# Four-head sets, inputs in three 64-row parts and scattered expert outputs in a one-core vision tower

## The chip, the core and the metric

The kernel runs on one core of a Trainium2 chip. The core has five engines with a queue of their own each: TensorE (PE in the profile, its weight loads PEld), VectorE (DVE), ScalarE (ACT), GpSimd (POOL) and SyncE (SP), which here only issues DMAs. Everything is fp32. The metric is the device time of one execution in microseconds, lower is better.

## What is computed

64 images of 49 patches (3136 tokens, width 192) go through three parts. In the reference, cut to what matters:

```python
# part 0: patch embedding, latent attention with rotary heads, then 128 experts, 6 per token
routed = jnp.zeros((T, H), x.dtype).at[token_buf].add(yb.reshape(E * CAP, H))   # yb: expert outputs, weighted
return (routed + shared).reshape(B, S, H)
# part 1: four encoder layers, each
#   q, k, v, c = x @ Wq + bq, x @ Wk + bk, x @ Wv + bv, x @ Wc + bc             # 12 heads of 16
#   two softmaxes over the head's patches: scores of q and k, and scores of the normed clusters c
#   context = (sum of both) @ v / 2;  x = layer_norm(x + context @ Wo + bo)
#   x = layer_norm(x + gelu(x @ Wi + bi) @ Wo2 + bo2)                           # 768 wide
# part 2: 8 experts, 2 per token, and a last norm
```

## The kernel before

Tokens are worked in 32 **turns** of two images (PAIR = 98 tokens). Six blocks run one after the other, each closed by a barrier of all engines; in a block each engine runs its own instruction stream, ordered by semaphore waits, and the streams are written so that a step works on three turns at once: turn A starts, B = A-1 is in the middle, T = A-2 is normed. What sets the order is thus the code of each engine alone.

* `block_embed_and_latent_attention`: 32 turns.
* `block_router_and_shared_expert`: 32 turns. Routing finds a slot (expert, place) for each of a token's 6 choices; POOL scatters the token's number into `slot_token` in DRAM with 6 indirect DMAs per turn (L619), and DVE keeps the 6 slot rows of each token (`keep["rows"]`, L600).
* `block_routed_experts`: 64 pairs of experts. POOL gathers the tokens of a pair with 3 indirect DMAs (L683), PE does the products (L710, L715 up; L726, L735, L739 down), and SP stores a pair's outputs by slot (`slot_out`, L651).
* `block_combine`: 32 turns. POOL gathers each token's 6 output rows out of `slot_out` with 6 indirect DMAs (L866), DVE adds them with their weights (L915) and norms (L917 to L925), PE turns the result (L900), ACT keeps it as columns in `keep["XT"]` (96 rows, two halves of the width; L889) and as rows in `keep["X"]` (L891), and copies the next turn's weights (L887).
* `block_bert`: four layers. In each, attention over 32 turns (`attention` of every engine), then the wide part (`mlp`) over 8 groups of 4 turns.
* `block_mixture`: 57 tiles of 128 token copies.

**Attention in a step.** ACT copies a turn's columns to `xs` (L1302). PE makes clusters c, queries q and keys k (L1057; the width is 2 halves of 96 rows, a 97th row of ones carries the bias; output is 2 halves of 6 heads, 96 rows) and values v (L1064). DVE and ACT spread the keys over `kd`, six copies of which each keeps one head's 16 rows (L1238, L1326), so that one matmul over 96 rows gives the scores of 6 heads (L1069, 4 matmuls of 294 columns). The norm of c is made by L1095 (PE) and ACT's L1321 and L1323; POOL makes `cT` and its spread copies `cd` (L1403, L1406), from which PE makes the second scores, again L1069. Each score has its softmax: for q and k on DVE and ACT (L1248, L1250, L1339, L1252 to L1256), for c on ACT, POOL and DVE (L1346, L1394, L1216 to L1229). DVE's L1232 adds them to P; PE turns P (L1106), ACT copies it (L1333), PE makes the context (L1124), ACT copies it (L1335), PE turns it (L1133), ACT copies it (L1342), PE makes the output (L1147), DVE adds the residual (L1260), the norm follows on DVE and POOL, and PE and ACT put the normed turn back into `keep["XT"]` (L1079, L1295). POOL's L1403 waits for `kd0`.

**The wide part in a group.** PE: up (L1157, 12 matmuls of 392 columns), then the turns back of the previous group's normed rows (L1166), then down (L1179, 24 matmuls of 192 columns). ACT: six gelus (L1367), two copies to `keep["XT"]` (L1372), one to `keep["X"]` (L1375). DVE and POOL norm the group (L1269 to L1281, L1427 to L1436). PE's L1166 waits for POOL's L1436; the down products wait for both copies of L1372, since they share PSUM banks with the turns.

## Time and profile before

| | |
|---|---|
| Time, median of 3 runs | 4992.44 us (4988.48 to 4997.32) |
| The profiled execution | 4993.49 us, its span 4991.7 us |
| PE busy | 4066.9 us (81%) |
| DVE, ACT, POOL busy | 2310.0, 1782.9, 1932.1 us |
| Mean granted TensorE clock | 0.85 of full |

The stages are found by the first and last start of a line that belongs to one of them. PE is busy in nearly all of them, but busy time of PE says little where its clock changes: at half the granted clock the same columns take twice the time and the engine looks fuller. So the stages are read one by one, each with its clock.

### The profile page before, as it was taken

Reading aid. Unit: us, or ns where it says so; the run is one execution under the profiler, and the core shown is the slowest. Engines: PE = TensorE matmul, PEld = TensorE weight load, DVE = VectorE, ACT = ScalarE, POOL = GpSimd, SP = SyncE. Lnnn points to the kernel's source line nnn. Section 1 sums busy time; section 2 is a strip of 40 time slices with the busy share of each in tenths; the row PEclk is TensorE's granted clock in tenths of the full one; section 3 lists DMA queues with packets and bytes.
Section 4 is the critical chain, followed back from the end, with each engine's and each line's share of the span. In section 5 each row is a group of like instructions: output and inputs, shape, how many; then the busy total and the mean of one; then the engine's idle time right before and its main releaser. Section 6 shows DMA issues by size and latency. Waiting matters only on the chain. (4 is left out here: it accounts for less than half of the span.)

```text
span 4991.7 us, 95674 instructions
## 1 busy us (share of the span) xinstructions
PE 4066.9 (81%) x32090; PEld 3358.2 (67%) x32090; DVE 2310.0 (46%) x5962; ACT 1782.9 (36%) x4771; POOL 1932.1 (39%) x2093
## 2 busy tenths in 40 slices
PE   7999799699999980049989899889989899877880
PEld 6777699688888870037767677667767677656880
DVE  6888467322222223346652566336652566334113
ACT  4555344222222210025542455335542455321330
POOL 0111255422222227745553555335553455421116
PEclk9999799899999995567779778887779778886995
DMA  1000000266666642200000000000000000012552
GB/s 45 24 25 25 26 0 0 87 209 209 210 208 209 209 156 64 47 18 0 0 3 5 11 0 0 8 11 0 0 1 7 11 0 0 0 53 88 171 169 67
DMA packets 113904, 296.66 MB, mean 59 GB/s; under 512 B 31946, under 2 KB 55530, under 8 KB 113714
## 3 DMA queue, kind: packets, MB, share of 16 engines
q1 hardware_dynamic: 83458, 243.82, 14.9%
q0 software_dynamic: 30384, 52.05, 4.8%
q8 instruction: 34, 0.56, 0.0%
q14 instruction: 28, 0.23, 0.0%
HBM read 262.29 MB, written 33.48 MB: 59 GB/s over the span
## 5 line engine op out<-in xcount | busy, mean ns | idle before, releaser
L806 DVE TENSOR_TENSOR ex_inter<-ex_gu,ex_sg 116x192 f32<-116x192 f32 x512 | 150.5, 352 | 683.9 <-ACT ex_sg L767 683.9
L683 POOL DMA_INDIRECT ex_xe<-x_rows,ex_ids x192 | 191.6, 998 | 684.7 <-PE ex_pT L695 631.9
L710 PE MATMUL ex_gu<-ex_xT,ex_wgu 128*116 128x192 f32 x2048 | 368.0, 333 | 15.3 <-DVE ex_xT L800 13.1
L710 PEld LDWEIGHTS ex_gu<-ex_xT,ex_wgu 128*116 128x116 f32 x2048 | 329.0, 181 | 51.8 <-issue 50.8
L767 ACT ACTIVATE ex_sg<-ex_gu 116x192 f32<-116x192 f32 x512 | 127.8, 336 | 513.2 <-PE ex_gu L715 513.2
L1406 POOL TENSOR_TENSOR ba_cd<-ba_cT,ba_own 96x588 f32<-96x588 f32 x256 | 293.6, 1167 | 10.0
L1157 PE MATMUL ba_p<-keep_XT,lw_wi 97*128 (+3 forms) x768 | 269.0, 506 | 2.1 <-issue 1.6
L1179 PE MATMUL ba_p<-lw_wo,bf_h 128*98 128x192 f32 x1536 | 256.9, 327 | 11.9 <-ACT keep_XT L1372 11.9
L1394 POOL TENSOR_TENSOR ba_E<-ba_E,ba_eye 128x588 f32<-128x588 f32 x128 | 186.5, 1457 | 204.6 <-ACT ba_E L1346 204.6
L900 PE MATMUL cb_p<-keep_ident,cb_xn 98*96 98x98 f32 x64 | 17.9, 383 | 302.6 <-DVE cb_xn L925 302.6
L1179 PEld LDWEIGHTS ba_p<-lw_wo,bf_h 128*98 128x98 f32 x1536 | 247.4, 165 | 18.7 <-issue 18.1
L1124 PEld LDWEIGHTS ba_p<-ba_V,ba_PT 128*64 128x64 f32 x3072 | 228.8, 176 | 36.9 <-issue 19.4
L866 POOL DMA_INDIRECT cb_G<-slot_out,cb_rows x192 | 202.0, 1052 | 81.0 <-issue 51.1
L1367 ACT ACTIVATE bf_h<-ba_p 128x392 f32<-128x392 f32 x192 | 95.5, 497 | 378.4 <-PE ba_p L1157 378.4
L1124 PE MATMUL ba_p<-ba_V,ba_PT 128*64 128x32 f32 x3072 | 225.0, 254 | 4.5 <-ACT ba_PT L1333 4.5
L1269 DVE TENSOR_TENSOR bf_y<-ba_p,bf_hb 98x192 f32<-98x192 f32 x128 | 45.8, 358 | 385.4 <-PE ba_p L1179 385.4
L1069 PE MATMUL ba_p<-ba_kd,ba_qT 96*64 96x294 f32 x1024 | 183.1, 476 | 50.2 <-issue 23.8
L1157 PEld LDWEIGHTS ba_p<-keep_XT,lw_wi 96*128 96x128 f32 (+1 forms) x768 | 149.1, 196 | 107.7 <-issue 12.8
L1069 PE MATMUL ba_p<-ba_cd,ba_cT 96*64 96x294 f32 x1024 | 218.2, 558 | 3.6 <-issue 3.6
L900 PEld LDWEIGHTS cb_p<-keep_ident,cb_xn 98*96 98x96 f32 x64 | 7.6, 173 | 313.0 <-issue 313.0
L619 POOL DMA_INDIRECT slot_token<-rt_token,rt_into x192 | 187.7, 978 | 75.8 <-issue 75.8
L945 POOL TENSOR_TENSOR ba_rstd<-ba_ve,keep_half 98x1 f32<-98x1 f32 x128 | 139.8, 1092 | 197.3 <-DVE ba_ve L1226 197.3
(302 smaller groups left out, 9957.7 us busy)
## 6 DMA issues: line engine op xcount, KB each, us to landing
ex_wgu<-wgu SPq DMA_DIRECT2D x128, 696.0 KB, 5.6
ex_wdn<-wdn SPq DMA_DIRECT2D x64, 768.0 KB, 4.7
mx_cur<-wa SPq DMA_DIRECT2D x57, 675.0 KB, 4.1
slot_out<-ex_ys SPq DMA_DIRECT2D x64, 288.0 KB, 4.8
la_xp<-xp SPq DMA_DIRECT2D x32, 294.0 KB, 2.8
moe_out<-mx_ob SPq DMA_DIRECT2D x57, 96.0 KB, 4.0
mx_w<-w SPq DMA_DIRECT2D x1, 4608.0 KB, 14.7
slot_token<-rt_token,rt_into POOLq DMA_INDIRECT x192, 2.1
```

Of the source, the lines that this page charges most:

```text
L619: pool.indirect_dma_start(d["slot_token_rows"], bass.IndirectOffsetOnAxis(ap=into[:, k:k + 1], axis=0), token[:], None, bounds_check=ROWS ...
L683: pool.indirect_dma_start(b["xe"][:, i % 2, c, :], None, d["x_flat"], bass.IndirectOffsetOnAxis(ap=ids[:, 3 * i + c:3 * i + c + 1], axis=0 ...
L710: pe.matmul(bank[half][f], w[:, at:at + FC], x[:, 0, :], start=half == 0, stop=False)
L806: dve.tensor_tensor(b["inter"][:, at, f, :], p["gu"][0:FC, 512 * f + CAP:512 * f + 2 * CAP], b["sg"][:, f, :], ALU.mult).then_inc(inter[f], 1)
L866: pool.indirect_dma_start(b["G"][:, u, k, :], None, d["slot_out_rows"], bass.IndirectOffsetOnAxis(ap=rows[:, u, k:k + 1], axis=0), bounds_ ...
L945: pool.tensor_tensor(b["rstd"][:], b["ve"][:], keep["half"][:], ALU.pow).then_inc(s["rstd"], 1)
L1069: mm = pe.matmul(ps[64 * im:64 * im + 64, 512 * a:512 * a + NI * PATCHES], left[:, a, PATCHES * im:PATCHES * im + SLOT], right[:, a, :, PA ...
L1124: mm = pe.matmul(p["p2"][64 * im:64 * im + 64, i * 32:(i + 1) * 32], b["PT"][:, im, i, :], b["V"][:, im, i, :, :].rearrange("p a d -> p (a ...
L1157: mm = pe.matmul(h_bank[j][:, 0:GCOLS], w["wi"][0:K, c, j * 128:(j + 1) * 128], keep["XT"][0:K, c, cols], start=c == 0, stop=c == 1)
L1179: mm = pe.matmul(p["p67"][0:PAIR, 512 * (r % 2):512 * (r % 2) + WIDTH], f["h"][:, j, r * PAIR:(r + 1) * PAIR], w["wo2"][:, j, :], start=j ...
L1394: pool.tensor_tensor(E1, E1, b["eye"][:].unsqueeze(1).to_broadcast([128, HEADS, PATCHES]), ALU.mult).then_inc(s["E1x"], 1)
L1406: ins = pool.tensor_tensor(b["cd"][:, a], b["cT"][:, a, 0:PAIR].unsqueeze(1).to_broadcast([HALF, NI, PAIR]), b["own"][:].unsqueeze(2).to_b ...
```

## The change

**Encoder, attention.** A head set now has 4 heads on 64 rows; there are 3 sets. The width of the input is in three parts of 64, each present in both row halves (`keep["XT"]` and `xs` are 128 rows by 3). PE works on quarters of the array: c from rows 0 to 63 and q from rows 64 to 127, interleaved (32 matmuls of 98 and 49 columns), then k and v in the same way (16 and 8). Sets 0 and 1 lie in the two row halves with both images, set 2 has one image in each half, hence 98 + 49 = 147 columns. The bias is a fourth part whose moving operand `first` is one in its first row. `kd` and `cd` are 4 copies of 147 columns (588) on 128 rows, one instruction each (kd on DVE straight out of PSUM; the copy kT and ACT's share of kd are gone); c, its square, its norm and q are 147 columns. Scores are 6 matmuls of 196 columns on 64 rows, in an order that takes the four quarters in turn. The loops over P and over the context now alternate the image, so neighbours use different halves. The second turn of the context (L1168) follows its copy at once. The turn back of a normed turn is 6 ordinary matmuls that write both row halves. Keys and values wait for E1 of the turn before, clusters and queries for its `shifted`, because the banks are shared anew.

**Encoder, wide part.** Up is 18 matmuls on 64 rows, the two row halves working on two different outputs (L1197); the bias is an operand of the gelu. A group's columns are put back by 4 ACT copies in place of 1 per half group (both row halves, three parts). PE's loop over groups is written out.

```diff
+            def clusters_and_queries():
+                for part in range(4):
+                    for u in range(4):
+                        mc = by_sets(w["wcq"], c_ps, part, 0, u)
+                        mq = by_sets(w["wcq"], q_ps, part, 1, u)
...
-                    for j in range(NFF):
+                    for j in range(0, NFF, 2):
+                        pe.wait_ge(s["imm"], 1)
                         pe.wait_ge(h_sb[j], A - 1)
-                        for c in range(2):
...
+                        for c in range(3):
+                            at = (3 * (j // 2) + c) * 128
+                            for half in range(2):
+                                rows = slice(64 * half, 64 * half + 64)
...
-                    for a, count in ((0, NI), (1, SPLIT)):
-                        ins = dve.tensor_tensor(b["kd"][:, a, 0:count], b["kT"][:, a, :].unsqueeze(1).to_broadcast([HALF, count, PAIR]),
...
+                    dve.tensor_tensor(b["kd"][:], k_ps.unsqueeze(1).to_broadcast([128, SET, COLS]),
...
+                        act.activation(to[0:64, :, 0:2], of[0:64], ACT.Copy)
+                        act.activation(to[64:128, :, 1:3], of[64:128], ACT.Copy)
+                        act.activation(to[0:64, :, 2], of[64:128, :, 1], ACT.Copy)
+                        act.activation(to[64:128, :, 0], of[0:64, :, 0], ACT.Copy).then_inc(xT[u], 1)
```

**Expert outputs.** A token's rank (0 to 5) is scattered with it: POOL writes the mark 8 x token + rank into `slot_mark`. After its products, POOL scatters each pair's outputs with 3 indirect DMAs (L682) to `pair_out[token, rank]`; the padding slots go to a spare rank. `pair_out` is zeroed by 32 plain DMAs of SP in the router's block, and `keep["rows"]` is gone. `block_combine` then loads a turn's 6 rows per token with one plain DMA, four turns ahead.

```diff
+            with sp.Fori(0, TURNS) as t:
+                sp.dma_start(d["pair_out"][t], zeros[:].to_broadcast([PAIR, RANKS, WIDTH])).then_inc(s["cleared"], 16)
...
+            def scatter(i):
+                pool.wait_ge(s["ys1"], i + 2)
+                for c in range(3):
+                    pool.indirect_dma_start(d["pair_out_rows"], bass.IndirectOffsetOnAxis(ap=marks[:, 3 * i + c:3 * i + c + 1], axis=0), b["ys"][:, i % 2, c, :], None,
...
+            def load(t, u):
+                sp.dma_start(b["G"][:, u], d["pair_out"][t, :, 0:TOPK, :]).then_inc(got[u], 16)
```

How the order changes on PE in a step of attention, from the norm of the clusters to the output product. Names: `ba_p` all PSUM banks of before, `ba_cv`, `ba_s1k`, `ba_s2q` those of after. Before:

```order
L1057 MATMUL ba_p<-ba_xs,lw_wc 96x98 x4
L1057 MATMUL ba_p<-ba_xs,lw_wq 96x98 x4
L1057 MATMUL ba_p<-ba_xs,lw_wk 96x98 x4
L1095 MATMUL ba_p<-ba_c,ba_block 96x196
L1064 MATMUL ba_p<-lw_wv,ba_xs 128x192
L1106 MATMUL ba_p<-keep_ident,ba_P 128x64 x12
L1069 MATMUL ba_p<-ba_kd,ba_qT 64x294 x4
L1124 MATMUL ba_p<-ba_V,ba_PT 64x32 x12
L1064 MATMUL ba_p<-lw_wv,ba_xs 128x192
L1133 MATMUL ba_p<-keep_ident,ba_C 96x128 x2
L1069 MATMUL ba_p<-ba_cd,ba_cT 64x294 x4
```

After, from the last keys and values on:

```order
L1075 MATMUL ba_s1k<-ba_first,lw_wkv 64x98
L1083 MATMUL ba_cv<-lw_wkv,ba_first 64x192
L1078 MATMUL ba_s1k<-ba_first,lw_wkv 64x49 x2
L1135 MATMUL ba_cv<-ba_c,ba_block 128x147
L1144 MATMUL ba_s1k<-keep_ident,ba_P 128x64 x12
L1106 MATMUL ba_s2q<-ba_kd,ba_qT 64x196 x6
L1163 MATMUL ba_cv<-ba_V,ba_PT 64x32 x12
L1168 MATMUL ba_cv<-keep_ident,ba_C 96x128 x2
L1106 MATMUL ba_s1k<-ba_cd,ba_cT 64x196 x6
L1116 MATMUL ba_cv<-keep_ident,ba_xn 64x98 x6
L1183 MATMUL ba_s2q<-lw_wo,ba_CT 98x192 x2
```

The norm product now stands behind all keys and values, nothing stands between the context and its turn, and every group is on half rows, half columns or both.

PE in a group of the wide part. Before:

```order
L1157 MATMUL ba_p<-keep_XT,lw_wi 128x392 x11
L1166 MATMUL ba_p<-keep_ident,bf_xn 96x98 x8
...
L1179 MATMUL ba_p<-lw_wo,bf_h 98x192 x12
...
L1179 MATMUL ba_p<-lw_wo,bf_h 98x192 x6
```

After:

```order
L1197 MATMUL ba_s1k<-keep_XT,lw_wi 128x392 x7
L1197 MATMUL ba_s2q<-keep_XT,lw_wi 128x392
L1197 MATMUL ba_s1k<-keep_XT,lw_wi 128x392
L1197 MATMUL ba_s2q<-keep_XT,lw_wi 128x392
L1197 MATMUL ba_s1k<-keep_XT,lw_wi 128x392
L1197 MATMUL ba_s2q<-keep_XT,lw_wi 128x392 x7
L1207 MATMUL ba_cv<-keep_ident,bf_xn 128x98 x8
...
L1220 MATMUL ba_cv<-lw_wo,bf_h 98x192 x12
```

The three steps, up, turns, down, keep their order; only the up products are cut differently.

## Rows read from the trace of the kernel before

**Rows 1.** Stages: stretch, its length, busy us (count) by engine, clock, DMA
```profile
core 0: us, PE busy (x) PEld busy (x) DVE busy (x) ACT busy (x) POOL busy (x), PEclk, DMA share, GB/s
566.00:943.00 377.00, 336.44 (x2816) 328.66 (x2816) 244.29 (x1184) 167.22 (x189) 201.26 (x256) 0.95 0.01 0
957.00:1857.00 900.00, 878.88 (x6528) 760.24 (x6526) 205.95 (x576) 180.46 (x641) 185.73 (x187) 0.99 0.64 202
1857.00:2186.00 329.00, 17.86 (x64) 7.55 (x64) 116.78 (x327) 25.30 (x96) 224.93 (x255) 0.50 0.23 52
2606.00:2756.00 150.00, 136.25 (x640) 105.36 (x640) 36.60 (x136) 39.42 (x75) 51.25 (x32) 0.96 0.02 7
```
**Rows 2.** Timeline, combine: start, length, engine, line, count, idle before and releaser
```profile
2002.03 0.42 DVE L915 SCALAR_TENSOR_TENSOR cb_a<-cb_G,cb_w,keep_Y 98x192 f32<-98x192 f32 x1 [2.08 <-ACT cb_w L887]
...
2005.43 0.15 DVE L922 TENSOR_SCALAR cb_ve<-cb_mv 98x1 f32<-98x1 f32 x1
...
2008.49 0.57 POOL L871 TENSOR_TENSOR cb_rstd<-cb_ve,keep_half 98x1 f32<-98x1 f32 x1
...
2009.20 0.38 DVE L925 TENSOR_SCALAR cb_xn<-cb_a,cb_mv,cb_rstd 98x192 f32<-98x192 f32 x1 [3.61 <-POOL cb_rstd L871]
...
2011.54 0.42 DVE L915 SCALAR_TENSOR_TENSOR cb_a<-cb_G,cb_w,keep_Y 98x192 f32<-98x192 f32 x1 [1.97 <-ACT cb_w L887]
```
**Rows 3.** The whole of attention's first layer (31 steps), and stretches within it
```profile
2215.30:2601.10 385.80, 346.67 (x2744) 269.44 (x2744) 246.13 (x491) 205.34 (x639) 218.43 (x245) 0.78 0.00 0
2242.20:2245.60 3.40, 2.05 (x23) 1.52 (x23) 2.92 (x5) 2.44 (x7) 1.61 (x2) 1.00 0.00 0
2245.70:2255.90 10.20, 10.20 (x60) 7.72 (x57) 5.18 (x12) 3.98 (x13) 5.45 (x7) 0.50 0.00 0
```
**Rows 4.** Timeline of one attention step wholly at the upper clock
```profile
2440.32 0.36 DVE L1260 TENSOR_TENSOR ba_y<-ba_p,ba_hb 98x192 f32<-98x192 f32 x1
...
2441.61 0.77 DVE L1216 TENSOR_REDUCE ba_z<-ba_E 128x12 f32<-128x588 f32 x1 [0.55 <-POOL ba_E L1394]
...
2444.17 1.24 DVE L1238 TENSOR_TENSOR ba_kd<-ba_kT,ba_own 96x588 f32<-96x588 f32 x2
...
2445.51 1.24 PE L1069 MATMUL ba_p<-ba_kd,ba_qT 96*64 96x294 f32 x8 [0.37 <-issue]
...
2446.54 1.33 PE L1124 MATMUL ba_p<-ba_V,ba_PT 128*64 128x32 f32 x24
...
2446.78 0.77 DVE L1248 TENSOR_REDUCE ba_mx<-ba_p 128x12 f32<-128x588 f32 x1 [1.08 <-PE ba_p L1069]
...
2451.10 0.36 DVE L1260 TENSOR_TENSOR ba_y<-ba_p,ba_hb 98x192 f32<-98x192 f32 x1
```
**Rows 5.** Timeline, PE on part of its array (experts, latent attention), upper clock
```profile
414.44 0.92 PE L287 MATMUL la_p<-la_kT,la_qT 64*64 64x49 f32 x48 [0.28 <-DVE la_kT L374]
...
1215.98 1.52 PE L739 MATMUL ex_y<-ex_wdn,ex_inter 116*64 116x192 f32 x16
1217.43 2.86 PE L710 MATMUL ex_gu<-ex_xT,ex_wgu 128*116 128x192 f32 x16
```
**Rows 6.** Timeline, PE, one group of the wide part and the start of the next
```profile
2641.17 8.08 PE L1157 MATMUL ba_p<-keep_XT,lw_wi 96*128 x24
2649.09 0.84 PE L1166 MATMUL ba_p<-keep_ident,bf_xn 98*96 98x98 f32 x8
2650.36 8.04 PE L1179 MATMUL ba_p<-lw_wo,bf_h 128*98 128x192 f32 x48 [0.43 <-ACT keep_XT L1372]
...
2658.23 4.12 PE L1157 MATMUL ba_p<-keep_XT,lw_wi 96*128 x12
```
**Rows 7.** The same group, the other engines
```profile
2641.37 0.36 DVE L1269 TENSOR_TENSOR bf_y<-ba_p,bf_hb 98x192 f32<-98x192 f32 x1 [1.20 <-PE ba_p L1179]
...
2647.06 1.81 POOL L1436 TENSOR_TENSOR bf_xn<-bf_yg,lw_rows 98x768 f32<-98x768 f32 x1
...
2649.73 0.88 ACT L1372 ACTIVATE keep_XT<-ba_p 96x392 f32 x2
```

More of the change, by code:

```diff
@@ L599, in _ @@
                 dve.scalar_tensor_tensor(into[:], b["s8"][:], -1.0, b["none"][:], ALU.add, ALU.add).then_inc(s["into"], 1)
-                dve.tensor_scalar(keep["rows"][:, t, :], b["s8"][:], -1.0, 0.0, ALU.add, ALU.max).then_inc(s["rows"], 1)
                 dve.wait_ge(s["out_ps"], n)
@@ L667, in _ @@
                     load_down(i + 2, u)
-                    store(i, u)
-            store(PAIRS - 2, 0)
-            store(PAIRS - 1, 1)
-            for u in range(2):
-                sp.wait_ge(stored[u], 16 * (PAIRS // 2 + 1))
         @block.gpsimd
@@ L847, in _ @@
         def _(sp):
+            def load(t, u):
+                sp.dma_start(b["G"][:, u], d["pair_out"][t, :, 0:TOPK, :]).then_inc(got[u], 16)
+            for u in range(AHEAD):
+                load(u, u)
             loads = attention_loads(w, d, 0) + ffn_loads(w, d, 0)
@@ L850, in _ @@
                 sp.dma_start(to, src).then_inc(s["first_w"], 16)
+            with sp.Fori(1, TURNS // AHEAD) as i:
+                for u in range(AHEAD):
+                    t = AHEAD * i + u
+                    sp.wait_ge(s["imm"], 1)
+                    sp.wait_ge(s["a5"], t - AHEAD + 2)
+                    load(t, u)
             sp.wait_ge(s["first_w"], 16 * len(loads))
@@ L1026, in mlp_steps, with mlp_steps_in_full @@
             step(None, GROUPS * l + 1, GROUPS)
+        def mlp_steps_in_full(l, step):
+            for q in range(GROUPS + 1):
+                n = GROUPS * (l - 1) + q + 2
+                step(n if q < GROUPS else None, n - 1 if q else None, q)
         @block.sync
@@ L1061, in values, with third, by_sets @@
-            def values(c):
-                K = HALF + c
-                return pe.matmul(p["p3"][:, 0:WIDTH], b["xs"][0:K, c, :], w["wv"][0:K, c, :], start=c == 0, stop=c == 1)
+            def third(part, half):
+                rows = slice(64 * half, 64 * half + 64)
+                x = b["xs"][rows, part, :] if part < 3 else b["first"][rows, :]
+                return rows, x.rearrange("p (m q) -> p m q", m=2)
+            def by_sets(wt, ps, part, half, u):
+                rows, x = third(part, half)
+                if u < 2:
+                    return pe.matmul(ps[64 * u:64 * u + 64, 0:PAIR].rearrange("p (m r) -> p m r", m=2), wt[rows, part, 64 * u:64 * u + 64], x[:, :, 0:PATCHES],
+                                     start=part == 0, stop=False)
+                im = u - 2
+                return pe.matmul(ps[64 * im:64 * im + 64, PAIR:COLS], wt[rows, part, 128:WIDTH], x[:, im, 0:PATCHES], start=False, stop=part == 3)
@@ new lines, in by_rows @@
+            def by_rows(wt, ps, part, half, im):
+                rows, x = third(part, half)
+                return pe.matmul(ps[64 * im:64 * im + 64, :], b["first"][rows, 0:64] if part == 3 else x[:, im, :], wt[rows, part, :], start=part == 0, stop=part == 3)
+            def clusters_and_queries():
[3 more added lines that the diff above has]
+                        mq = by_sets(w["wcq"], q_ps, part, 1, u)
+                mc.then_inc(s["c_ps"], 1)
+                mq.then_inc(s["q_ps"], 1)
```

355 lines of the change are left out of this document (180 added, 175 removed).

## The prediction

> **What bounds it now.** I read the stage windows first, each with its clock, because PE is busy 81% of the span and that says little where its clock changes. In the router and the experts PE is busy 336 of 377 us and 879 of 900 us at nearly full clock [rows 1]: PE's own columns set these two. In the combine PE is busy 18 us of 329, DVE 117 and POOL 225 [rows 1]. The timeline of one turn shows why it lasts 9.51 us (2002.03 to 2011.54): DVE ends at 2005.58, and the norm waits 3.61 us for a 0.57 us power of POOL (L871), which stands behind the six gathers in POOL's queue [rows 2]. The gathers bind. In attention the first layer takes 385.8 us for 31 steps, 12.4 us each, at a mean clock of 0.78 [rows 3]; there are four layers, so some 128 steps. A step wholly at the upper clock (2.4 GHz) takes 10.78 us [rows 4]. In it PE waits, and DVE waits 1.08 us for scores and 0.55 us for POOL's exponents: a loop through all engines binds there. A mean of 0.78 between 0.5 and 1.0 is 56% of the time at the upper clock, 216 us or 20.0 steps of 10.78; the other 11 steps took 169.8 us, 15.4 us each, and there PE is busy without a gap (10.20 of 10.20 us at 0.50) [rows 3]. So attention is two kernels: at the upper clock the loop binds, at the lower one PE. What precedes the fall is 3.40 us in which PE works only 2.05 us [rows 3]. In the wide part PE is busy 136 of 150 us per layer at 0.96 [rows 1]: PE binds, 17.06 us a group (2641.17 to 2658.23) [rows 6], 8 groups a layer.
>
> **The combine.** After the change POOL has the power alone, and a turn is the serial ring of one turn: from the first sum to DVE's last small step 3.55 us (2002.03 to 2005.58), then the power about 0.8 with its two handovers, then from the norm 2009.20 to the next first sum 2011.54, 2.34 us [rows 2]. The turn back is six matmuls, not two; by the columns of [rows 6], 1.72 ns each (8.08 us for 12 of 392) and twice that at this stage's 0.50, the third pair costs +0.33 if the halves overlap and +1.3 if none do; I take +0.7. That makes 7.4 us, less 2.1 a turn, 32 turns: -66; the loads are one plain DMA, four turns ahead, and the first sum no longer waits for gathers at the start, -8. Sum **-74**, bounds -55 (no overlap) and -82.
>
> **The experts and the router.** POOL gets three scatters beside three gathers in a pair. In the combine six indirect DMAs, a copy and a power fit in 9.51 us [rows 2]; a pair of experts has 14.1 us (900 us, 64 pairs [rows 1]), so six in a pair leave PE the bound. The last pair's scatters end 2 to 3 us after its products: +2. In the router 32 zeroing DMAs of about 0.6 MB move where DMA is 1% busy [rows 1]; they can only delay POOL's own scatters in the first turns: 0 to +25, I take +4. Together **+6**. The experts move 202 GB/s at a DMA share of 0.64 [rows 1], and the scatter writes what SP stored before, so no new bytes.
>
> **Attention at the upper clock.** DVE's kd is two instructions of 588 columns in 1.24 us; one of 588 is near DVE's own 0.77 for 588 (L1248): -0.47. The scores, 4 matmuls of 294 on half the columns, took 1.24; six of 196 on quarters have the same 1176 columns, 0.5 us if four go at once, and I take 0.9: -0.34, on the path since DVE waits for them. POOL's cd becomes one instruction for two as well, so POOL is free sooner, and DVE's 0.55 us wait for POOL's exponents (L1216) shrinks: -0.2 [rows 4]. The step falls by 1.0 to **9.8** (9.5 to 10.0).
>
> **Attention at the lower clock.** Projections: before, 12 matmuls of 98 and two of 192 columns, 2.7 us at 1.72 ns a column [rows 6]. Four quarters at once are seen in L287: 24 matmuls of 49 columns in 0.92 us, about 0.03 each with the last one's tail taken off [rows 5]. For c and q that is 16 x 0.03 + 16 x 0.042 (98 columns, a quarter of 1.72 ns) = 1.1; for k and v the 192 columns of v bind, 4 x 0.33 = 1.3. Total 2.4, so -0.3. Scores twice -0.34. Contexts are 1.33 for 12 of 32 columns [rows 4]; neighbours now lie in different halves, so about 0.7: -0.6. Turns of P -0.15, the turn back of six +0.3. Sum -1.4 at the upper clock, -2.9 at the lower: 12.5, and with waits that PE now meets 12.0 to 13.2, I take **13.0**, 2.4 less than 15.4.
>
> **The mix.** A spell at the upper clock ended before in a few us of waits, and more waits than before are left when PE has less to do. So I let its share of the time fall from 0.56 to 0.50: steps per us 0.50/9.8 + 0.50/13.0 = 0.0895, 11.2 us a step, less 1.25, 128 steps: **-160**. Bounds -55 (see the new wait below) and -200 (share 0.6, 9.8 and 12.5).
>
> **The wide part.** What decides is the chain behind the last down product of a group: DVE's sum at 2641.37, POOL's last normed rows at 2647.06 + 1.81 = 2648.87, PE's turns at 2649.09 [rows 6, 7]. Before, up took 8.08 us and ended at 2649.25, so it hid this chain. After, up is 9 pairs of 392 columns (two row halves at once), 9 x 0.67 = 6.1 us: PE ends at 2647.3 and waits 1.8 us. The gain in up is nothing. Then the down products wait for the first half's copies: one of 0.44 before (0.88 for two), four now, two of 0.44 and two of half the columns, about 0.3 each: +1.1 us, bounds +0.7 and +1.4. So at the upper clock a group costs 18.2 instead of 17.06. And PE's work between 2647.3 and 2651.5 is 0.84 us of 4.2, thinner than the 2.05 of 3.40 that preceded the fall in attention, where the clock then stayed at 0.50 for at least 10.2 us [rows 3]. I take it that it falls here in each group too: of 10.2 us PE works nearly 9, half of which is lost, +4.4. A group 22.6 us, +5.5, for the 7 of a layer's 8 groups that have a predecessor: 28 x 5.5 = +154; the four first groups gain their shorter up, -8. **+146**; without the fall 28 x 1.1 - 8 = +23.
>
> The Trainium skill, "TensorE: Matmul & The Clock Gate", section "HAM oscillation — how this bites in real kernels", says that bursts parted by waits can fall back to half the clock again and again; [rows 3] agree, and by that rule the case with the fall is the likelier one, at 4911, while a gate that overlooks such waits gives 4788.
>
> **Sum.** The profiled run took 4993.49 us, 1.1 above the median. 4993 - 74 + 6 - 160 + 146 = **4911**.
>
> **Rivals.** (1) The wide part keeps the upper clock, since up and down are dense and the hole is short: +23 for +146, 4788. For it: the stage has 0.96 now, holes of 0.4 us included; against it: the two waits here come to 3.4 us, eight times that. 25%. (2) Slower: attention stays at the lower clock, because quarters leave PE less to do and waits everywhere: 13.1 a step, +0.66 x 128 = +85; with the rest -74 + 6 + 146, 5156. The upper-clock steps of before already wait, and still hold 56%, which speaks against it. It decides from a share of 0.30: there the step is 11.8 us, and -78 from attention is what the other terms, +78, need. 10%. (3) A new wait takes what is saved: keys and values stand behind E1 of the turn before and behind clusters and queries, and the array changes its cut some eight times a step. Price: 0.8 us of the mean step's gain of 1.25, between DVE's waits of 0.55 and 1.08 [rows 4]; a step 12.0, -56, 5015. 15%. (4) Products that add into one bank don't overlap, so quarters bring nothing: 56 small matmuls in a step at about 0.11 us each (L1124) against 2.7, +3.5 us a step, up +6 us a group: about 5600. L739 of the experts has 8 in 1.52 us, 0.19 for 192 columns where 1.72 ns would make 0.33 [rows 5], so they do overlap. 3%. (5) It doesn't do what it says (the scatters bind the experts): under 1%, held in (3).
>
> In [rows 5] the experts' L739 and L710, whose cut differs, follow each other without a gap (1215.98 + 1.52 against 1217.43). The Trainium skill, "TensorEngine Tiling (Array Packing)", section "Key Properties", says that changing the cut drains TensorE first; the row does not bear that out for two of the cuts, and if it held for all, the sum would be (3)'s.
>
> **How the numbers follow.** Forecast 47%, (1) 25%, (3) 15%, (2) 10%, (4) 3%. The range runs from 4775, a little under (1), to 5020, just over (3), and leaves out (2), (4) and the far end of (1). A measurement of this kernel tells about 0.2%, 10 us. Faster than about 4982: the forecast, (1) and 0.02 of (3), 0.74; within 0.2%: 0.05 of (3); slower: 0.08 of (3), (2) and (4), 0.21.
>
> **What would show it.** Combine near 7.4 us a turn with DVE's wait for POOL gone; attention steps of 9.8 at clock 1.0 and 13 at 0.5, share near a half; in the wide part a wait of PE for L1436's successor of 1.8 us in each group and one for the four copies of 1.5 us, clock near 0.7 for the stage. Wrong would be a clock of 0.95 there, an attention clock below 0.65, or experts longer than 905 us.

## The result, and the profile after

The changed kernel takes 4805.84 us (median of 4 runs, 4801.63 to 4810.13), the kernel before beside it 4991.78 us: a ratio of 0.9626, 95% interval 0.961 to 0.9643. So it is faster by 186 us, where 82 were forecast. The time lies inside the range given (4775 to 5020), but the size of the gain was missed by more than a factor of two. The profiled execution has a span of 4799.9 us, 191.8 less than that of before.

The stage windows of the changed kernel, with the columns of [rows 1]: the router, the combine, attention in the first layer, and seven groups of the wide part in the first and the second layer.

```profile
core 0: us, PE busy (x) PEld busy (x) DVE busy (x) ACT busy (x) POOL busy (x), PEclk, DMA share, GB/s
548.00:930.90 382.90, 339.23 (x2816) 330.73 (x2816) 240.14 (x1154) 170.10 (x192) 194.11 (x249) 0.94 0.20 58
1876.00:2103.00 227.00, 38.67 (x372) 29.51 (x372) 111.30 (x311) 27.18 (x93) 17.03 (x31) 0.50 0.23 70
2147.40:2488.90 341.50, 278.64 (x5702) 213.78 (x5700) 251.45 (x457) 178.76 (x542) 176.61 (x214) 0.88 0.00 0
2511.80:2649.80 138.00, 114.48 (x638) 90.38 (x634) 32.05 (x119) 51.19 (x105) 44.89 (x29) 0.91 0.00 1
3048.60:3182.60 134.00, 110.54 (x638) 87.20 (x634) 32.05 (x119) 51.19 (x105) 44.86 (x29) 0.95 0.00 1
```

The same stretches of the kernel before, cut at the same instructions:

```profile
2217.70:2602.40 384.70, 344.53 (x2722) 267.29 (x2720) 245.35 (x487) 203.67 (x632) 217.24 (x245) 0.78 0.00 0
2625.60:2745.10 119.50, 115.11 (x556) 89.77 (x555) 32.02 (x119) 31.80 (x63) 44.87 (x29) 1.00 0.01 2
1874.70:2169.80 295.10, 17.30 (x62) 7.31 (x62) 111.24 (x310) 24.56 (x93) 211.64 (x241) 0.50 0.24 53
547.90:925.70 377.80, 336.44 (x2816) 328.66 (x2816) 244.00 (x1185) 170.15 (x192) 195.30 (x249) 0.95 0.04 7
```

Cut in this way (31 steps or turns, and 7 groups, from the first to the last power of POOL in the stage; the experts from the first to the last product of L710, now L725) the two traces give a full account:

| stage | before | after | difference | forecast |
|---|---|---|---|---|
| router | 377.8 | 382.9 | +5.1 | +6, with the experts |
| experts | 885.6 | 885.2 | -0.4 | in the line above |
| combine and the way to attention | 295.1 + 47.9 | 227.0 + 41.5 | -74.5 | -74 |
| attention, four layers | 1532.6 | 1360.9 | -171.7 | -160 |
| wide part, seven groups of four layers | 477.7 | 543.9 | +66.2 | with the next line |
| ways into and out of the wide part | 217.0 | 198.9 | -18.1 | +146 for both |
| everything else | | | +1.6 | 0 |
| span | 4991.7 | 4799.9 | -191.8 | -82 |

One term carries the miss: the wide part cost 48 us and not 146.

**The combine.** The timeline of one turn of the changed kernel, answering to [rows 2]:

```profile
1992.54 0.42 DVE L923 SCALAR_TENSOR_TENSOR cb_a<-cb_G,cb_w,keep_Y 98x192 f32<-98x192 f32 x1 [2.77 <-ACT cb_w L893]
...
1996.18 0.55 POOL L886 TENSOR_TENSOR cb_rstd<-cb_ve,keep_half 98x1 f32<-98x1 f32 x1 [6.83 <-DVE cb_ve L930]
1996.86 0.38 DVE L933 TENSOR_SCALAR cb_xn<-cb_a,cb_mv,cb_rstd 98x192 f32<-98x192 f32 x1 [0.75 <-POOL cb_rstd L886]
...
1997.48 1.25 PE L907 MATMUL cb_p<-keep_ident,cb_xn 98*64 98x98 f32 x12 [6.22 <-DVE cb_xn L933]
...
1999.90 0.42 DVE L923 SCALAR_TENSOR_TENSOR cb_a<-cb_G,cb_w,keep_Y 98x192 f32<-98x192 f32 x1 [2.66 <-ACT cb_w L893]
```

DVE's wait for POOL fell from 3.61 to 0.75 us, the six matmuls take 1.25 us where the two transposes took 0.56, and the turn is 7.36 us in place of 9.51.

**Attention.** The timeline of DVE and POOL in a step of the changed kernel that is wholly at the upper clock, answering to [rows 4]:

```profile
2181.11 0.10 DVE L1273 TENSOR_SCALAR ba_ve<-ba_mv 98x1 f32<-98x1 f32 x1
...
2182.73 0.76 DVE L1284 TENSOR_TENSOR ba_kd<-ba_s1k,ba_own 128x588 f32<-128x588 f32 x1
...
2184.69 0.77 DVE L1293 TENSOR_REDUCE ba_mx<-ba_s2q 128x12 f32<-128x588 f32 x1 [0.91 <-PE ba_s2q L1106]
...
2188.09 1.88 DVE L1301 TENSOR_TENSOR ba_E<-ba_E,ba_rz 128x588 f32<-128x588 f32 x1
...
2191.48 0.10 DVE L1273 TENSOR_SCALAR ba_ve<-ba_mv 98x1 f32<-98x1 f32 x1
```
```profile
2188.01 1.33 POOL L1436 TENSOR_TENSOR ba_E<-ba_E,ba_eye 128x588 f32<-128x588 f32 x1 [0.64 <-ACT ba_E L1384]
```

The step takes 10.37 us, not 9.8. The spread of the keys (0.76) and PE's time for the scores (0.90, in the rows below) came as forecast, though DVE's wait for the scores fell only from 1.08 to 0.91, half of what was taken off for it. What did not come as forecast at all is L1301, DVE's scaling of the exponents, 1.88 us where the same operation (L1256) took 0.97 before. It now starts 0.08 us after POOL's product with the mask, and ends 0.6 us after that has ended. In the kernel before the same operation met another one of POOL, a short one, and ended 0.64 us after it:

```profile
2450.18 0.97 DVE L1256 TENSOR_TENSOR ba_E<-ba_E,ba_rz 128x588 f32<-128x588 f32 x1
2449.92 0.59 POOL L1418 TENSOR_TENSOR ba_hb<-keep_X,lw_rows 98x192 f32<-98x192 f32 x1
```

PE in the same step:

```profile
2182.96 0.59 PE L1144 MATMUL ba_s1k<-keep_ident,ba_P 64*128 64x64 f32 x12 [1.40 <-DVE ba_P L1279]
2183.75 0.90 PE L1106 MATMUL ba_s2q<-ba_kd,ba_qT 64*64 64x196 f32 x12 [0.20 <-DVE ba_kd L1284]
2184.67 0.89 PE L1163 MATMUL ba_cv<-ba_V,ba_PT 128*64 128x32 f32 x24
```

The clock falls in attention every four or five steps now, every two or three before. (Besides, each layer ends in a spell of 17 to 31 us at the lower clock that begins in its last steps, in this kernel and in all others here; it is why the clock of a layer without any other fall reads 0.98.) Windows of the changed kernel: the stretch ahead of a fall, the spell behind it, and the same stretch of a later step that no fall follows.

```profile
2158.00:2161.40 3.40, 1.83 (x36) 1.38 (x36) 2.46 (x5) 1.49 (x4) 2.01 (x3) 1.00 0.00 0
2161.50:2171.70 10.20, 9.78 (x151) 7.80 (x151) 6.14 (x13) 4.55 (x14) 4.53 (x6) 0.50 0.00 0
2181.60:2185.00 3.40, 1.83 (x36) 1.42 (x37) 2.46 (x5) 1.49 (x4) 2.01 (x3) 1.00 0.00 0
```

It is the picture of [rows 3]: a stretch in which PE works only 1.83 of 3.40 us at the upper clock, the wait of 1.40 us for DVE's P within it, and then 10.2 us at the lower one (1.2 GHz). But the stretch is as thin in every step at the upper clock, and only one in four or five is followed by a fall.

**The wide part.** PE in one group that keeps the upper clock, answering to [rows 6], and ACT's four copies, answering to [rows 7]:

```profile
3054.91 0.86 PE L1207 MATMUL ba_cv<-keep_ident,bf_xn 98*128 98x98 f32 x8 [1.55 <-POOL bf_xn L1476]
3057.37 8.04 PE L1220 MATMUL ba_cv<-lw_wo,bf_h 128*98 128x192 f32 x48 [1.60 <-ACT keep_XT L1416]
```
```profile
2539.95 0.49 ACT L1413 ACTIVATE keep_XT<-ba_cv 64x392 f32 x1 [1.13 <-PE ba_cv L1207]
2540.45 0.49 ACT L1414 ACTIVATE keep_XT<-ba_cv 64x392 f32 x1
2540.96 0.33 ACT L1415 ACTIVATE keep_XT<-ba_cv 64x196 f32 x1
2541.30 0.33 ACT L1416 ACTIVATE keep_XT<-ba_cv 64x196 f32 x1
```

Both waits are there (1.55 us for POOL's rows, 1.60 us for the copies), and the group takes 18.18 us. In 10 of the 28 groups the clock stays up; the others hold a fall: 14 of them, at 19.86 us each, with the clock down for 3.4 us, and four of about 21 us with the clock down for 6.8. At 28 x 18.18 = 509 us the falls account for 543.9 - 509.0 = 35 us, where 123 us were forecast for them.

### The profile page after: what moved, and what is told of

Read it like the earlier page. It is cut to its first block and busy times, and to the rows that moved or that the text cites. A ratio compares the mean times of both kernels' runs of the same rounds, so it can differ in the third digit from the quotient of the medians.

```text
span 4799.9 us, 122897 instructions
## 1 busy us (share of the span) xinstructions
PE 3779.5 (79%) x45850; PEld 3143.0 (65%) x45850; DVE 2331.0 (49%) x5803; ACT 1762.4 (37%) x4578; POOL 1747.9 (36%) x1933
## 5 line engine op out<-in xcount | busy, mean ns | idle before, releaser
L725 PE MATMUL ex_gu<-ex_xT,ex_wgu 128*116 128x192 f32 x2048 | 368.0, 333 | 15.3 <-DVE ex_xT L815 13.2
L725 PEld LDWEIGHTS ex_gu<-ex_xT,ex_wgu 128*116 128x116 f32 x2048 | 329.0, 181 | 51.9 <-issue 50.9
L682 POOL DMA_INDIRECT pair_out<-ex_ys,ex_marks x192 | 193.3, 1007 | 457.7 <-ACT ex_ys L793 416.5
L1220 PE MATMUL ba_cv<-lw_wo,bf_h 128*98 128x192 f32 x1536 | 292.0, 356 | 45.0 <-ACT keep_XT L1416 45.0
L782 ACT ACTIVATE ex_sg<-ex_gu 116x192 f32<-116x192 f32 x512 | 127.8, 337 | 513.7 <-PE ex_gu L730 513.7
L1220 PEld LDWEIGHTS ba_cv<-lw_wo,bf_h 128*98 128x98 f32 x1536 | 274.7, 183 | 59.5 <-issue 52.3
L1436 POOL TENSOR_TENSOR ba_E<-ba_E,ba_eye 128x588 f32<-128x588 f32 x128 | 171.2, 1337 | 122.8 <-ACT ba_E L1384 122.8
L625 POOL DMA_INDIRECT slot_mark<-rt_mark,rt_into x192 | 187.1, 974 | 76.4 <-issue 76.4
L1301 DVE TENSOR_TENSOR ba_E<-ba_E,ba_rz 128x588 f32<-128x588 f32 x128 | 211.6, 1653 | 4.4
L730 PE MATMUL ex_gu<-ex_xT,ex_wgu 64*116 64x192 f32 x2048 | 199.8, 334 | 0.0
L730 PEld LDWEIGHTS ex_gu<-ex_xT,ex_wgu 64*116 64x116 f32 x2048 | 160.8, 176 | 30.2 <-issue 30.2
L1075 PE MATMUL ba_cv<-ba_xs,lw_wcq 64*64 64x98 f32 x1536 | 144.5, 286 | 41.2 <-ACT ba_xs L1347 41.2
L1083 PE MATMUL ba_cv<-lw_wkv,ba_xs 64*64 64x192 f32 x1536 | 176.6, 369 | 0.0
L1662 ACT ACTIVATE mx_h<-mx_hp,mx_cur 128x128 f32<-128x128 f32 x342 | 94.4, 375 | 217.7 <-PE mx_hp L1619 217.7
```

The lines of the kernel that those rows point to most:

```text
L625: pool.indirect_dma_start(d["slot_mark_rows"], bass.IndirectOffsetOnAxis(ap=into[:, k:k + 1], axis=0), mark[:, k:k + 1], None, bounds_chec ...
L682: pool.indirect_dma_start(d["pair_out_rows"], bass.IndirectOffsetOnAxis(ap=marks[:, 3 * i + c:3 * i + c + 1], axis=0), b["ys"][:, i % 2, c ...
L725: pe.matmul(bank[half][f], w[:, at:at + FC], x[:, 0, :], start=half == 0, stop=False)
L730: mm = pe.matmul(bank[half][f], w[rows, at:at + FC], x[rows, 1, :], start=False, stop=half == 1)
L1075: return pe.matmul(ps[64 * u:64 * u + 64, 0:PAIR].rearrange("p (m r) -> p m r", m=2), wt[rows, part, 64 * u:64 * u + 64], x[:, :, 0:PATCHE ...
L1083: return pe.matmul(ps[64 * im:64 * im + 64, :], b["first"][rows, 0:64] if part == 3 else x[:, im, :], wt[rows, part, :], start=part == 0, ...
```

## The experiments

Each kernel is one edit of the changed kernel, unless it says otherwise. Lengths are those of the table's stretches; a layer of attention is 31 steps. "Less" is against 4805.84 us. The kernel before had medians of 4991.0 to 4997.2 us beside the experiments, so a difference of some 6 us between two kernels says nothing by itself; there the stretches of the trace are compared.

**1. Filling the hole of the wide part.**

```diff
+                    if A is not None:
+                        pe.wait_ge(h_sb[0], A)
+                        for _ in range(7):
+                            pe.matmul(h_bank[0][0:PAIR, 0:PAIR], keep["ident"][0:PAIR, 0:PAIR], keep["ident"][0:PAIR, 0:PAIR], start=True, stop=True)
                     for u in range(2):
                         pe.wait_ge(s["imm"], 1)
                         pe.wait_ge(g["xn"], B)
...
+                    if B is not None:
+                        for _ in range(4):
+                            pe.matmul(h_bank[0][0:PAIR, 0:PAIR], keep["ident"][0:PAIR, 0:PAIR], keep["ident"][0:PAIR, 0:PAIR], start=True, stop=True)
```

> The changed kernel with matmuls whose result nobody reads, put on PE in the wide part: 7 of 98 columns (about 1.2 us at the upper clock) where PE waits 1.55 us for POOL's normed rows, and 4 (0.7 us) where it waits 1.61 us for the copies. Theory (the clock falls after a thin stretch of PE, 0.86 us of work in the 4 us around the turns): the mean clock of the seven groups of each layer goes from 0.91 to 0.95 up to 1.00, and they take 7 x 18.18 = 127.3 us in place of 138.0 and 134.0; the four layers save about 35 us, 4771 us. Rival (the falls have another cause, such as the dense products before and after): the pattern of falls stays, and the time is 4806 us or a little more.

Measured: 4770.56 us (4761.54 to 4779.57), 35 us less. The window of the same seven groups, and PE in one of them:

```profile
2506.90:2633.80 126.90, 118.42 (x792) 95.94 (x788) 32.05 (x119) 51.29 (x105) 44.95 (x29) 1.00 0.00 1
```
```profile
2511.61 1.45 PE L1204 MATMUL ba_s1k<-keep_ident 98*98 98x98 f32 x14
2513.24 0.87 PE L1211 MATMUL ba_cv<-keep_ident,bf_xn 98*128 98x98 f32 x8 [0.18 <-POOL bf_xn L1483]
2513.95 0.86 PE L1218 MATMUL ba_s1k<-keep_ident 98*98 98x98 f32 x8
2515.64 8.04 PE L1227 MATMUL ba_cv<-lw_wo,bf_h 128*98 128x192 f32 x48 [0.84 <-ACT keep_XT L1423]
```

All 28 groups take 18.13 us at a clock of 1.00. The two holes together cause the falls (which of them does more was not tried), and the falls cost 4 layers x 7 to 11 us. What is left against before, 126.9 against 119.5 a layer, is mostly the copies, as experiment 7 bears out.

**2. Filling attention's wait for P.**

```diff
+                if A is not None and B is not None:
+                    pe.wait_ge(s["imm"], 1)
+                    pe.wait_ge(s["E1"], B)
+                    for _ in range(5):
+                        pe.matmul(p["s1k"][0:PAIR, 0:PAIR], keep["ident"][0:PAIR, 0:PAIR], keep["ident"][0:PAIR, 0:PAIR], start=True, stop=True)
                 if B is not None:
                     pe.wait_ge(s["imm"], 1)
                     pe.wait_ge(s["P"], B)
```

> The changed kernel with 5 matmuls of 98 columns whose result nobody reads (0.85 us at the upper clock) on PE in each attention step, where it waits 1.40 us for DVE's P. Theory (falls follow a thin stretch of PE): no falls, each layer 31 x 10.36 = 321 us in place of 337 to 342, mean clock 1.00 for 0.88 to 0.91; the four layers save some 77 us, 4729 us. Rival (the falls don't hang on that wait): the clock stays near 0.89, and at the lower clock the added 1.7 us exceed the wait, so the time is 4806 to 4820 us.

Measured: 4726.82 us (4725.30 to 4728.33), 79 us less.

```profile
2152.90:2476.10 323.20, 277.00 (x6016) 220.32 (x6008) 257.83 (x457) 179.11 (x542) 176.57 (x214) 0.98 0.00 0
```

Every step but a layer's last is 10.36 us at a clock of 1.00. Added work that nobody reads made the kernel faster by 1.6%: near the theory's number, and the rival's is out. 68 of the 79 us are in attention (1293.0 us for 1360.9), less than 77 since each layer's last step stays at 12.36 us. Another 8 are in the wide part, which the edit does not touch: there the falls happened to be shorter.

**3. The same in the kernel before,** with 3 matmuls into its bank for P.

```diff
+                if A is not None and B is not None:
+                    pe.wait_ge(s["imm"], 1)
+                    pe.wait_ge(s["E1"], B)
+                    for _ in range(3):
+                        pe.matmul(p["p45"][0:PAIR, 0:PAIR], keep["ident"][0:PAIR, 0:PAIR], keep["ident"][0:PAIR, 0:PAIR], start=True, stop=True)
```

> The kernel before with 3 such matmuls (0.5 us) in each attention step, where its PE waits 0.83 us for P. Theory (most of what attention gained by the change is fewer and cheaper spells at the lower clock, and only 0.4 us a step is a shorter step): the steps stay near 10.8 us, a layer takes 334 us in place of 383 to 385, all four save 195 us, 4797 us, about the time of the changed kernel. Rival (the gain is in the shorter work itself): the kernel before keeps falling every two or three steps, 4992 us or more.

Measured: 4817.77 us (4815.51 to 4820.04), 0.9647 of the kernel before (0.9619 to 0.9675).

```profile
2221.40:2557.70 336.30, 294.94 (x2914) 232.85 (x2912) 248.97 (x487) 205.60 (x635) 221.78 (x245) 0.98 0.00 0
```
```profile
2308.90 0.68 PE L1104 MATMUL ba_p<-keep_ident 98*98 98x98 f32 x6
2310.04 0.74 PE L1111 MATMUL ba_p<-keep_ident,ba_P 64*128 64x64 f32 x12 [0.46 <-DVE ba_P L1237]
```

Steps of 10.75 us in 28 of 31, and a layer of 336.3 us. The time is 20 us above the one expected: 9 us are the layers, and 12 are the ways into and out of attention, which grew. Five added lines bring the kernel before to within 12 us of the changed one. So it is a fair reckoning that of attention's 171.7 us only (10.76 - 10.36) x 124 = 50 are the shorter step, and the other 122 are time that the clock no longer takes.

**4. POOL's product behind DVE's scaling.**

```diff
                     pool.wait_ge(s["E1"], B)
+                    pool.wait_ge(s["imm"], 1)
+                    pool.wait_ge(s["P2"], B)
```

> The changed kernel with one wait more: POOL starts its product on the exponents (L1436, 1.33 us) only when DVE has ended its scaling of the other exponents (L1301, 1.88 us, before the change 0.97). Theory (these two instructions run at the same time since the change and hold each other up, which gave back 0.9 us of the step): L1301 falls to about 0.8 us; the sum over P then waits for POOL, so a step at the upper clock is 10.2 to 10.4 us, near today's 10.36. Rival (L1301 is slower by its own layout): it stays at 1.88 us and the step grows to 11.3 us or so.

Measured: 4727.03 us (4724.25 to 4729.80), 79 us less. DVE and POOL around the scaling:

```profile
2190.50 0.77 DVE L1301 TENSOR_TENSOR ba_E<-ba_E,ba_rz 128x588 f32<-128x588 f32 x1
```
```profile
2191.44 1.34 POOL L1438 TENSOR_TENSOR ba_E<-ba_E,ba_eye 128x588 f32<-128x588 f32 x1 [1.66 <-DVE ba_E L1301]
2192.81 0.77 DVE L1263 TENSOR_REDUCE ba_z<-ba_E 128x12 f32<-128x588 f32 x1 [0.71 <-POOL ba_E L1438]
```

L1301 is 0.77 us in all 128 steps, and the step 10.22 us: an added wait that costs nothing. Nor does it gain much by itself, as DVE now waits 0.71 us for the product. This much was expected; that the falls vanished as well, but for one at the start of the last layer, was not. A layer takes 319.1 us (322.1 in the last), its clock is 0.98 and PE's wait for P 1.22 us in place of 1.40. The thin stretch is still there: PE works 1.96 us from 2184.00 to 2187.40.

**5. Without POOL's product.**

```diff
-                    pool.tensor_tensor(E1, E1, b["eye"][:].unsqueeze(1).to_broadcast([128, HEADS, PATCHES]), ALU.mult).then_inc(s["E1x"], 1)
+                    pool.sem_inc(s["E1x"], 1)
```

> The changed kernel without POOL's product of the exponents with the mask (L1436), so the softmax of the clusters keeps terms that the reference drops. Theory (this product and DVE's L1301 hold each other up): L1301 goes from 1.88 to 0.77 us, DVE no longer waits for the product, and a step at the upper clock takes 9.6 us, near the 9.8 that was forecast without this meeting; attention's layers take 298 us if the clock stays up and up to 318 us if its share of lower clock stays, so 4640 to 4720 us. Rival (another chain binds the step at the upper clock, PE's own or ACT's): L1301 falls to 0.77 as well, but the step stays above 10.1 us.

Measured, one run: 4622.85 us, a little below the range expected. This kernel leaves out a part of the softmax.

```profile
2186.86 0.77 DVE L1301 TENSOR_TENSOR ba_E<-ba_E,ba_rz 128x588 f32<-128x588 f32 x1
```
```profile
2151.80:2446.80 295.00, 251.45 (x5729) 193.10 (x5721) 227.13 (x457) 179.44 (x544) 136.68 (x185) 0.98 0.00 0
```

A step is 9.42 us, 0.94 less than 10.36, and DVE has no wait left but those for scores and exponents. So POOL's product costs the step 0.94 us in all, by the collision now or by the wait in experiment 4, which gave back only 0.14 of it. The forecast had it as a wait of DVE of 0.35 us (0.55 less 0.2), and 9.42 + 0.35 = 9.77 is near its 9.8. What the step would be with a product that neither meets DVE's scaling nor is put behind it, no run shows. PE's wait for P is 0.42 us here, and the clock does not fall ahead of a layer's end.

**6. Clusters and queries apart.**

```diff
             for part in range(4):
                 for u in range(4):
                     mc = by_sets(w["wcq"], c_ps, part, 0, u)
+            for part in range(4):
+                for u in range(4):
                     mq = by_sets(w["wcq"], q_ps, part, 1, u)
```

> The changed kernel with all 16 products of the clusters ahead of all 16 of the queries, so that neighbours use the two column halves but one row half only. Theory (four quarters work at once, also where they add into one bank): clusters and queries together take 2.0 us at the upper clock in place of 1.18 (2188.83 to 2190.01). PE's wait of 1.40 us for P hides the 0.8 us, so a step stays at 10.36 us at the upper clock; PE being busier there, falls of the clock get rarer, not more. Rival (small products are bound by their start and the quarters bring nothing): 1.2 us as before.

Measured, one run: 4746.89 us. The 32 products took 2.08 us (2180.03 to 2182.11) in place of 1.18 (2188.83 to 2190.01), from the first of them to the first of the values: products of all four quarters do overlap while they add into a bank, which takes rival (4) out.

```profile
2184.51 0.59 PE L1146 MATMUL ba_s1k<-keep_ident,ba_P 64*128 64x64 f32 x12 [0.48 <-DVE ba_P L1281]
```
```profile
2152.20:2474.90 322.70, 277.43 (x5750) 217.80 (x5741) 256.88 (x457) 182.00 (x543) 177.18 (x215) 0.98 0.00 0
```

And PE being slower, its wait shrinks to 0.48 us, the clock stays up until a layer's end, and the kernel gains 59 us. Rarer falls had been expected, but not that nearly all would go.

**7. Two copies in place of four.**

```diff
                         act.activation(to[0:64, :, 0:2], of[0:64], ACT.Copy)
-                        act.activation(to[64:128, :, 1:3], of[64:128], ACT.Copy)
-                        act.activation(to[0:64, :, 2], of[64:128, :, 1], ACT.Copy)
-                        act.activation(to[64:128, :, 0], of[0:64, :, 0], ACT.Copy).then_inc(xT[u], 1)
+                        act.activation(to[64:128, :, 1:3], of[64:128], ACT.Copy).then_inc(xT[u], 1)
```

> The changed kernel without the two smaller of the four ACT copies of each half group in the wide part (L1415, L1416: the middle third of the rows in one row half and the first in the other are not renewed, so the result is not the reference's). Theory (the down products wait for the first half's four copies): the wait of 1.61 us falls by 0.67 to 0.94 us, a group at the upper clock takes 17.5 us in place of 18.18, and 28 groups save 19 us, more where a fall of the clock goes with the wait. Rival (gelus or POOL's norm bind the start of down): 18.2 us a group.

Measured, one run: 4750.47 us.

```profile
2553.94 9.72 PE L1220 MATMUL ba_cv<-lw_wo,bf_h 128*98 128x192 f32 x48 [0.93 <-ACT keep_XT L1414]
```
```profile
3035.80:3160.00 124.20, 105.50 (x638) 83.23 (x634) 32.04 (x119) 42.02 (x77) 44.84 (x28) 0.99 0.00 1
```

The wait is 0.93 us and a group at the upper clock 17.50 us, as computed. The 28 groups take 500.1 us in place of 543.9: 19 us for the copies and 25 us for falls that no longer come (6 groups have one in place of 18). This kernel leaves out the renewal of one of the three parts in each row half.

**8. The combine's ring.**

```diff
-                act.wait_ge(s["a5"], m)
-                act.activation(b["w6"][:], keep["w6"][:, t, :], ACT.Copy).then_inc(s["w6"], 1)
+            def normed(n, t):
                 act.wait_ge(s["x_ps"], n)
...
+                act.wait_ge(s["a5"], n)
+                act.activation(b["w6"][:], keep["w6"][:, t + 1, :], ACT.Copy).then_inc(s["w6"], 1)
+                normed(n, t)
```

> The changed kernel with ACT copying a turn's weights in the combine as soon as the sums of the turn before are done, ahead of that turn's columns and rows. Theory (a turn of 7.32 us is one serial ring: sums, power, norm, turn back, two copies, weights, sums): the ring then closes after the norm, and a turn takes 4.7 to 4.8 us, 31 x 2.55 = 79 us less, 4727 us. Rival (the plain loads of 441 KB a turn or the power bind next): above 5.5 us a turn.

Measured: 4716.66 us (4710.92 to 4722.40), 89 us less. The norm of a turn, and the first sum of the next right behind it:

```profile
1994.64 0.38 DVE L938 TENSOR_SCALAR cb_xn<-cb_a,cb_mv,cb_rstd 98x192 f32<-98x192 f32 x1 [0.66 <-POOL cb_rstd L886]
1994.94 0.42 DVE L928 SCALAR_TENSOR_TENSOR cb_a<-cb_G,cb_w,keep_Y 98x192 f32<-98x192 f32 x1
```

31 turns take 144.6 us, 4.66 each: the turn of 7.32 us was that ring, and the loads keep up.

**9. Zeroing in the latent attention.** A DMA a turn, behind the two that store its rows.

```diff
+                sp.dma_start(d["pair_out"][n - 2], zeros[:].to_broadcast([PAIR, RANKS, WIDTH])).then_inc(s["cleared"], 16)
...
-            with sp.Fori(0, TURNS) as t:
-                sp.dma_start(d["pair_out"][t], zeros[:].to_broadcast([PAIR, RANKS, WIDTH])).then_inc(s["cleared"], 16)
```

> The changed kernel with the 32 DMAs that zero the outputs' place issued one a turn in the latent attention, in place of all at once in the router's block. Theory (they delay POOL's scatters of marks and slot DMAs in the first 100 us of the router, where the DMA share is 0.82 and then 0.57): the router is 5 us shorter and the latent attention, at 44 GB/s, does not grow, 4801 us. Rival (the 5 us are from the marks, six scatters a turn as before but another copy): nothing changes, 4806 us.

Measured, one run: 4797.27 us. The router:

```profile
550.80:927.00 376.20, 335.70 (x2816) 328.05 (x2816) 239.86 (x1154) 170.10 (x192) 194.42 (x249) 0.95 0.04 7
```

376.2 us in place of 382.9, with the latent attention at 513.7 as before: the DMAs cost the router 5 to 7 us, the bit that was forecast. Up to 700 us POOL waits 16.0 us for its own scatters to land, 27.2 in the changed kernel and 15.7 before, so it is by these scatters that the DMAs delay it.

**10 and 11. A longer step behind the added wait.** To the kernel of experiment 4, a small operation of DVE, then a larger one:

```diff
+                    dve.tensor_scalar(b["spare"][:], b["mv"][:, 1:2], 1e-12, None, ALU.add)
                     dve.tensor_scalar(b["ve"][:], b["mv"][:, 1:2], 1e-12, None, ALU.add).then_inc(s["ve"], 1)
```
```diff
+                    dve.tensor_copy(b["spare"][:], keep["ident"][:])
                     dve.tensor_scalar(b["ve"][:], b["mv"][:, 1:2], 1e-12, None, ALU.add).then_inc(s["ve"], 1)
```

> The kernel pool_after_p2 (step 10.22 us, no fall of the clock in attention) with one small operation of DVE more in each step (about 0.1 us, written to a spare column). If the falls stayed away because of the step's length and of how the steps lie in time, then a step of 10.3 to 10.4 us brings them back: layers of about 340 us, clock 0.89, 4810 us. If they stayed away because POOL's wait moved PE's work within the step, the clock stays at 1.00, and a layer is 31 x 10.33 = 322 us, 4735 us.

> The kernel pool_after_p2 with a copy of 128 columns on DVE in each step (about 0.3 us, to a spare buffer), since the small operation of p2_longer ran inside the reciprocal's tail and left the step at 10.23 us. If the falls stay away because of the step's length and how steps lie in time, a step of 10.4 to 10.5 us brings them back: layers of 335 to 345 us at a clock near 0.89. If they stay away because POOL's wait moved PE's work within the step, the clock stays at 1.00 and a layer is 31 x 10.45 = 324 us.

Measured, one run each: 4729.33 and 4724.83 us. Neither did what it was made for: the operations ran in the tail of the reciprocal ahead of them, and the step stayed at 10.23 and 10.25 us.

```profile
2191.73 0.23 DVE L1270 RECIPROCAL ba_rz<-ba_z 128x12 f32<-128x12 f32 x1
2191.88 0.17 DVE L1273 COPY ba_spare<-keep_ident 128x128 f32<-128x128 f32 x1
```

The clock stayed up in both, but for one fall at the start of the first layer in experiment 10, which says little at steps so near 10.22. Experiment 5 does not decide it either: its steps are 9.42 us, far from 10.22, and have no fall, but PE's wait for P is short in it.

**12. All that helped, together:** the edits of 4, 1, 8 and 9, and that of 2 with 3 matmuls.

> The changed kernel with everything that helped in the runs before: POOL's product after DVE's scaling, 3 filling matmuls in each attention step, 7 and 4 in each group of the wide part, ACT's weights of the combine ahead of the columns, zeroing in the latent attention. If the savings add: attention 4 x 22 = 88 us less, wide part 36, combine 82, router 5, from 4806 us to about 4595 us. If the filling delays PE once POOL waits (PE's products and P meet otherwise), attention gives 60 in place of 88: 4625 us.

Measured: 4598.09 us (4595.95 to 4603.41), 0.9215 of the kernel before (0.9199 to 0.9232). Attention's first layer:

```profile
2064.80:2384.00 319.20, 266.30 (x5887) 209.78 (x5886) 230.21 (x457) 178.81 (x542) 176.64 (x214) 0.98 0.00 0
```

The seven groups of the wide part take 126.9 us a layer and the combine 144.8. The savings add, 208 us below the changed kernel and 393 below the one before.

## Why the prediction was off, step by step

* **Combine** (-74, turn 7.4 us): measured -74.5 and 7.32. The ring was read off the rows of one turn, and experiment 8 shows that it was the ring.
* **Router and experts** (+6, of which +4 and +2): +5.1 and -0.4. The reason given for the router, the zeroing DMAs ahead of POOL's scatters, is shown by experiment 9; the +2 for the last scatters of the experts did not come there.
* **Attention at the upper clock** (9.8 us): wrong, 10.36. The spread of the keys gave 0.48 as forecast, but the wait for the scores 0.17 and not 0.34. And taking 0.48 us out of DVE and 1.2 out of POOL moved POOL's L1436 onto DVE's L1301, which grew from 0.97 to 1.88 us; DVE's wait of 0.55 us for POOL's exponents went away by it, in place of shrinking by 0.2. Experiment 4 shows the collision, and experiments 4 and 5 that the product costs the step 0.8 to 0.94 us, however it is placed in them. The prediction left L1301 at the time it had before and never set the new start of one beside that of the other. There were two hints: other operations of DVE on 588 columns take 0.77 in the same step [rows 4], and the 0.97 of before was already a meeting with POOL, as its two rows above show.
* **Attention at the lower clock** (13.0 us): too low. By the prediction's own reckoning, the first layer's 341.5 us at a clock of 0.88 are 259.5 us at the upper clock, 25.05 steps of 10.36, and the other 5.95 took 82.0 us, 13.8 each. (The one kind of step that lies wholly at 0.50, 12.37 us, is a layer's last and was 12.76 before at 0.53, so it is not the one that was forecast.) Projections at the upper clock, from start to start: 1.18 and 1.43 us against 1.1 and 1.3.
* **The mix** (share of the upper clock falls from 0.56 to 0.50): wrong in its sign. A clock of 0.88 to 0.91 is a share of about 0.78. That a PE with less to do falls more often was the reasoning; before, PE was busy 90% of attention (84% in steps wholly at the upper clock) and fell every two or three steps, now it is busy 82% (79%) and falls every four or five. The mean busy share does not decide it. One wait in the step has a hand in it: experiments 2, 5 and 6 shrink the wait for P to 0.4 or 0.5 us, and experiment 4 to 1.22, and all falls but those at the layers' ends and one more are gone; experiment 3 does the same to the kernel before. Its length alone does not decide either, as it was 0.83 us before, with more falls than at 1.40 now.
* These errors went against each other. The mean step came to 10.97 us where 11.2 was forecast, so that attention's term of -160 looks good at -172; the three numbers under it are not, and that the sum came out near is luck. (The far bound of that term, -200, is -219 by its own numbers.)
* **The wide part at the upper clock** (18.2 us a group): 18.18, with both waits in their places and sizes (1.55 and 1.60 us against 1.8 and 1.5).
* **The fall in the wide part** (+4.4 us in each of 28 groups, +123): this is the term that failed. The mechanism was right, and experiment 1 shows it, but 18 groups fell and not 28, and a fall costs 1.7 us in most of them (19.86 against 18.18), for the clock is down 3.4 us there, or 6.8 in four, and not 10.2. The length was carried over from attention's row, where most spells are of 10.2 us before and all but the layers' last are now. The clock of the stage came to 0.91 in two layers and 0.95 in two, the latter being what the prediction had named as a sign that it was wrong. The falls together are 35 us, and that accounts for 88 us of the miss; the ways into and out of the wide part, 18 us shorter and not 8, for another 10.
* **The rivals.** (1), that the wide part keeps its clock, gave 4788 and is nearer to 4806 than the forecast is, though its reason does not hold: the clock falls. (3) was right that a new wait takes back part of the steps' gain, but it was a meeting of two engines' instructions and not the array's changes of cut or the keys' wait: where PE waits for no other engine, its groups follow each other within 0.02 us (2183.75 + 0.90 against 2184.67) to 0.11 us (2186.34 + 0.90 against 2187.35) when the cut changes. (2) and (4) are out.

The row shows DVE's L1301 held up by POOL's L1436 for as long as that lasts: 2188.01 + 1.33 = 2189.34, and the scaling ends 0.63 us later, at 2189.97. The Trainium skill, "SBUF — State Buffer", section "SBUF: two separate sides", says that GpSimd and a VectorE operation with two inputs in SBUF, as L1301 is, share one pair of ports as an exclusive lock, held for the whole instruction by whichever starts first. The trace agrees, 1.88 us for 0.77, and by that rule the collision could have been foreseen from the two starts alone, had the new timetable been drawn up.

The Trainium skill, "TensorE: Matmul & The Clock Gate", section "HAM oscillation — how this bites in real kernels", describes bursts that each start at half the clock because of the wait of some 3 to 5 us ahead of them. In these traces waits of 1.4 to 1.6 us bring falls already, but not each does: 18 of 28 groups with the same two waits fell.

What stays open: why the kernel before, whose PE was busier, fell more often, why a wait of 1.22 us brings next to no fall where one of 1.40 does and one of 0.83 did, why of equally thin stretches only some are followed by a fall, and whether the length of the step plays a part beside the wait. Experiments 10 and 11 were to tell and did not.
